# Moving a bias to GpSimd, a product to VectorE and key projections to other places in a fused attention and recurrence kernel

**Profile.** How to read it: one execution, slowest core, us unless ns; L and a number is a source line. 1 busy time by engine, 2 the same in 40 slices (tenths; PEclk the granted TensorE clock), 3 DMA queues, 4 the chain that set the end, 5 groups by cost and what they waited for, 6 DMA issues and landing times.

```text
span 192.2 us, 3555 instructions; the slowest of 8 cores (187.9 to 192.2 us)
## 1 busy us (share of the span) xinstructions
PE 170.9 (89%) x1258; PEld 136.6 (71%) x1258; DVE 113.6 (59%) x295; ACT 100.6 (52%) x288; POOL 34.6 (18%) x45
## 2 busy tenths in 40 slices
PE   7596899989999899999996999879869789699973
PEld 2585666657899797999975889748548636487942
DVE  4253998854501286869983674669995189932031
ACT  2153599952864275631273384517970459707610
POOL 8547000008000001617952000000000200000000
PEclk9789999999999999999999978999999999999999
DMA  5614579999990082000000000000000000000000
GB/s 115 209 43 123 148 186 302 296 329 334 341 373 13 0 331 109 0 3 2 0 3 0 2 0 3 0 0 0 0 0 3 0 2 3 2 3 0 0 0 27
DMA packets 5282, 15.88 MB, mean 83 GB/s; under 512 B 866, under 2 KB 3058, under 8 KB 4498
## 3 DMA queue, kind: packets, MB, share of 16 engines
q1 hardware_dynamic: 4832, 15.28, 24.7%
q10 hardware_dynamic: 434, 0.40, 0.8%
HBM read 14.94 MB, written 0.72 MB: 81 GB/s over the span
## 4 chain that ended last, share of the span: by engine, by line
PE 60%; DVE 16%; ACT 10%; issue 7%; DMA 3%; POOL 2%; POOLq 0%; DVEq 0%; ACTq 0%
PE bank L742 27%; PE bank L914 6%; ACT AREA L1214 5%; PE bank L894 5%; PE bank L749 5%; DMA X<-xT 3%; PE bank L710 2%; DVE AREA L1493 2%; PE bank L868 2%; PE bank L781 2%; PE bank L885 2%; DVE AREA L1496 1%; DVE bank L1588 1%; PE bank L826 1%; POOL QST L1758 1%
## 5 line engine op out<-in xcount | busy, mean ns | idle before, releaser
L742 PE MATMUL bank<-AREA,W 128*128 128x128 f32 x280 | 35.2, 282 | 0.6 <-DVE AREA L1520 0.6
L742 PEld LDWEIGHTS bank<-AREA,W 128*128 128x128 f32 x280 | 33.7, 197 | 2.4 <-DVE AREA L1520 1.1
L894 PE MATMUL bank<-CON,AREA 128*128 128x128 f32 x128 | 19.6, 278 | 4.2 <-ACT AREA L1214 4.1
L894 PEld LDWEIGHTS bank<-CON,AREA 128*128 128x128 f32 x128 | 14.0, 140 | 9.9 <-issue 9.3
L1171 ACT ACTIVATE Y<-AREA 128x256 f32<-128x256 f32 x12 | 5.0, 416 | 27.9 <-DVE AREA L1440 27.9
L1214 ACT ACTIVATE AREA<-AREA,NM 128x256 f32<-128x256 f32 x32 | 15.9, 501 | 6.2 <-DVE NM L1496 6.0
L742 PEld LDWEIGHTS bank<-Y,W 128*128 128x128 f32 x120 | 14.7, 191 | 5.4 <-issue 2.4
L742 PE MATMUL bank<-Y,W 128*128 128x128 f32 (+1 forms) x120 | 16.9, 294 | 1.5 <-issue 0.7
L1214 ACT ACTIVATE AREA<-bank,NM 128x256 f32<-128x256 f32 x32 | 14.8, 477 | 3.7 <-DVE NM L1484 3.7
L710 PE MATMUL bank<-IDLE 128*128 128x512 bf16 x48 | 14.4, 429 | 1.0 <-DVE IDLE L1328 1.0
L914 PE MATMUL bank<-AREA,VP 128*32 128x128 f32 (+1 forms) x192 | 14.8, 312 | 0.0
(11 more groups left out here) (190 smaller groups left out, 309.8 us busy)
## 6 DMA issues: line engine op xcount, KB each, us to landing
W<-wts SPq DMA_DIRECT2D x2, 2048.0 KB, 12.2
W<-wts SPq DMA_DIRECT2D x2, 768.0 KB, 15.1
W<-wts SPq DMA_DIRECT2D x1, 1536.0 KB, 27.7
W<-wts SPq DMA_DIRECT2D x1, 1280.0 KB, 20.3
W<-wts SPq DMA_DIRECT2D x1, 1152.0 KB, 17.4
W<-wts SPq DMA_DIRECT2D x1, 1024.0 KB, 24.3
W<-wts SPq DMA_DIRECT2D x2, 256.0 KB, 6.2
SP<-con SPq DMA_DIRECT2D x1, 512.0 KB, 15.0
```

Source lines behind the costliest of these rows:

```text
L742: last = pe.matmul(ps[:, mt * n:(mt + 1) * n], wt(name, kt, m0 + mt * P, m0 + (mt + 1) * P), rhs(kt), start=(kt == 0), stop=(kt == kts - 1))
L894: last = pe.transpose(ps[:, kt * S + i * R:kt * S + (i + 1) * R], PR[:, (BEFORE[k] + v) % HEADS, i, kt * P:(kt + 1) * P], ident)
```

**Old kernel.**

| | before |
|---|---|
| time, median of 3 | 192.37 us (191.9 to 192.62) |
| the profiled execution | 194.1 us, span of its slowest core 192.2 us (cores 187.9 to 192.2) |
| PE busy | 170.9 us, 89% of the span, 1258 matmuls |
| DVE busy | 113.6 us, 59% |
| ACT busy | 100.6 us, 52% |
| POOL busy | 34.6 us, 18% |
| chain that ended last | PE 60%, DVE 16%, ACT 10%, issue 7%, DMA 3%, POOL 2% |

**Task.**

```python
x = block0(x, ctx)      # LN, cross attention over 256 context rows, + residual; LN, gelu MLP, + residual
x = block1(x, ctx)      # RWKV: token shift, low-rank mixes, recurrence, group norm, gated output; then its FFN
x = block2(x, ctx)      # LN, self attention; LN, cross attention over ctx; LN, gelu MLP, each + residual
x = adapter(x, ctx)     # cross attention without norm, scaled by alpha, + residual

# block0, first residual          hidden = out @ cproj_w + cproj_b + residual
# block0, second residual         y = gelu(LN(hidden) @ fc_w + fc_b) @ proj_w + proj_b ; return hidden + y
# block1, token shift             sx = concat([state[:, 1:2] - xa[:, :1], xa[:, :-1] - xa[:, 1:]])   (second half: state[:, 0:1])
# block1, recurrence              out = einsum('bhi,bhij->bhj', r_t, u * (k_t v_t) + s) ; s = k_t v_t + w_t * s
# block2, cross attention         k, v = split(ctx @ w_kv + b_kv)
# adapter                         k = ctx @ w_k.T
```

**Modification.**

- The biases `o0_b`, `pr0_b` and `pr1_b` are added by GpSimd to the old rows (`residual_bias(i)`, i = 0, 1, 3; i = 2 is the former one), and VectorE adds old rows and product in one instruction for both tiles. VectorE waits for GpSimd before it does.
- `k3` is split into two halves of four matmuls: one stands in place of `warm 3` before `mixed 0 decay`, one in place of `busy 2, 0` in the scan.
- The second tile of the keys of attention 2, `k 2 1`, moves from the first MLP to the norm before the FFN, in place of `warm 3`; ScalarE drains it after the FFN's functions.
- The context row that precedes row 0 in the token shift is copied after the first stream's MLP output (and `rwkv_out`) and no longer in the norm.
- The bonus product is one VectorE instruction after the last scan step; before, ScalarE copied the sums out of PSUM and GpSimd multiplied.

```diff
 
     out = [("table", LOG_EXP), ("warm", 11)] + each(("center", 0)) + [("k", 0, 0), ("key_mask",), ("k_split", 0, 0)] + each(("rstd", 0))
     out += [("fold_bias", 0), ("bias_put", 0), ("k", 0, 1), ("k_split", 0, 1)] + split("q", 0) + [("masks",), ("q_stack", 0, 0), ("v", 0)]
+    out += [("residual_bias", 0)]
     out += attend(0, between={0: [("q_stack", 0, 1), ("v_put", 0)], 1: [("q_stack", 0, 2)], 3: [("q_stack", 0, 3)]})
-    out += norm(1, table=GELU, filler=[("k", 2, 0)])
-    out += mlp(0, meanwhile=[("k", 2, 1)])
-    out += norm(2, table=EXP_TANH, filler=[("v", 2)]) + each(("shift",)) + [("v_put", 2), ("k3",)] + each(("lora",)) + [("mean_weights",)]
+    out += norm(1, table=GELU, filler=[("k", 2, 0)]) + [("residual_bias", 1)]
+    out += mlp(0)
+    out += norm(2, table=EXP_TANH, filler=[("v", 2)]) + each(("shift",)) + [("v_put", 2)] + each(("lora",)) + [("mean_weights",)]
     decay, values, keys, receptance, gate = range(NMIX)
-    out += each(("lowrank", decay)) + [("lowrank", 0, keys)] + each(("mix", decay)) + [("warm", 3), ("mixed", 0, decay), ("lowrank", 1, keys), ("mixed", 1, decay)]
+    out += each(("lowrank", decay)) + [("lowrank", 0, keys)] + each(("mix", decay)) + [("k3", 0), ("mixed", 0, decay), ("lowrank", 1, keys), ("mixed", 1, decay)]
     out += each(("mix", values), ("mix", keys), ("mixed", values)) + [("decay",)] + each(("mix", receptance), ("lowrank", gate), ("mixed", keys), ("mix", gate))
 
-    during = {1: each(("mixed", receptance)), 2: [("mixed", 0, gate)], 3: [("ruk",)], 4: [("mixed", 1, gate)], 5: [("gate", 0)], 6: [("ruk_sum",), ("gate", 1), ("table", LOG_EXP)], 7: [("bonus",)],
-              8: [("busy", 2, 0)], 9: [("busy", 2, 1)]}
+    during = {1: each(("mixed", receptance)), 2: [("mixed", 0, gate)], 3: [("ruk",)], 4: [("mixed", 1, gate)], 5: [("gate", 0)], 6: [("ruk_sum",), ("gate", 1), ("table", LOG_EXP)],
+              8: [("k3", 1)], 9: [("busy", 2, 1)]}
     for m in range(STEPS + SCAN_LAG):
         out += [("spread", m)] * (m < STEPS) + [("scan", m)] + [("gather", m - SCAN_LAG - 1)] * (m > SCAN_LAG) + during.get(m, [])
     out += [("gather", STEPS - 1)]
-    out += each(("wkv",)) + each(("hcenter",)) + [("warm", 2)] + each(("hrstd",)) + [("fold_k3",)] + each(("rwkv_out",))
-    out += norm(3, table=SIGMOID, filler=[("fold_bias", 4), ("warm", 3)]) + each(("shift2",), ("ffn",)) + [("bias_put", 4)] + [("table", LOG_EXP)] + each(("ffn_out",))
+    out += [("bonus",)] + each(("wkv",)) + each(("hcenter",)) + [("warm", 2)] + each(("hrstd",)) + [("fold_k3",)] + each(("rwkv_out",))
+    out += norm(3, table=SIGMOID, filler=[("fold_bias", 4), ("k", 2, 1)]) + each(("shift2",), ("ffn",)) + [("bias_put", 4), ("late_keys",)] + [("table", LOG_EXP)] + each(("ffn_out",))
     out += norm(4, filler=[("fold_row",), ("row_put",), ("warm", 1)]) + [("pick", 0), ("k", 1, 0), ("q", 1, 0), ("burst", 1, 0, 4)]
     out += attend(1, own, {0: [("k", 1, 1), ("q", 1, 1), ("v", 1)], 2: [("fold_bias", 5), ("v_put", 1)], 3: [("burst", 1, 4, 4), ("bias_put", 5)], 9: [("pick", 1)]})
-    out += [("residual_bias",)] + norm(5, own) + [("q", 2, 0), ("burst", 2, 0, 4)]
+    out += [("residual_bias", 2)] + norm(5, own) + [("q", 2, 0), ("burst", 2, 0, 4)]
     out += attend(2, own, {0: [("q", 2, 1), ("warm", 4)], 1: [("warm", 3)], 2: [("warm", 2)], 3: [("burst", 2, 4, 4)]})
-    out += norm(6, own, table=GELU, filler=[("fold_v3",)]) + mlp(1, own)
+    out += norm(6, own, table=GELU, filler=[("fold_v3",)]) + [("residual_bias", 3)] + mlp(1, own)
     return out + [("warm", 3), ("adapt_scores",), ("warm", 4), ("adapt_turn",), ("warm", 3), ("adapt_out",)]
 
 
...
         first_state_done = sem("first_state_done")
         rstate_ready, last_rstate_ready = sem("rstate_ready"), sem("last_rstate_ready")
         wkv_added = sem("wkv_added")
-        usum_ready, ruk_ready, bonus_ready = sem("usum_ready"), sem("ruk_ready"), sem("bonus_ready")
+        usum_ready, ruk_ready = sem("usum_ready"), sem("ruk_ready")
         wkv_ready, hnorm_squared = per_stream("wkv_ready"), per_stream("hnorm_squared")
         hnorm_rstd, hnorm_scaled, gated = per_stream("hnorm_rstd"), per_stream("hnorm_scaled"), per_stream("gated")
         ffn_in, ffn_squared, ffn_gated = per_stream("ffn_in"), per_stream("ffn_squared"), per_stream("ffn_gated")
...
                 out = OT[:, :, s * R:(s + 1) * R]
                 if k:
 
-                    pe.wait_ge(*((picked, 2) if k == 1 else (residual_biased, 1)))
+                    pe.wait_ge(*((picked, 2) if k == 1 else (residual_biased, 3)))
                     pe.wait_ge(mean_weights_ready, 1)
                     mean = open_bank(("mean", s, k + 4))[:, 0:R]
                     for t in range(DT):
...
                 pe.wait_ge(ffn_squared[s], 1)
                 linear(("fv", s), "fv", lambda kt: MX[0][s][:, kt, :])
 
-            def adapter_keys():
-                linear(("k3",), "k3", lambda kt: C[:, kt, :], n=S)
+            def adapter_keys(mt):
+                linear(("k3", mt), "k3", lambda kt: C[:, kt, :], n=S, m0=mt * P, mts=1)
 
             def adapter_values(mt):
 
...
 
             def fold_keys():
 
-                pe.wait_ge(*emptied(("k3",)))
+                for mt in range(DT):
+                    pe.wait_ge(*emptied(("k3", mt)))
                 linear(("fold_k3",), "q3", lambda kt: K3[:, kt, :], n=S)
 
             def fold_values():
...
                 act.activation(first, ps[:, 0:n], ACT.Identity, bias=bias, scale=scale)
                 act.activation(whole_[:, tile, 0:n], ps[:, 0:n], ACT.Identity, bias=bias, scale=scale).then_inc(drain_sem(key), 1)
 
-            def keys(k, tile):
+            def late_keys():
+                keys(2, 1, late=True)
+
+            def keys(k, tile, late=False):
                 act.wait_ge(vectors_loaded, 16)
                 if k:
-                    if tile == 0:
+                    if tile == 0 or k == 2 and not late:
                         return
                     act.wait_ge(key_bias_ready, {2: 1, 1: 2}[k])
                     key = ("k", k, tile)
...
                 key = ("hvar", s)
                 inverse_root(key, rows_of(bank(key)), RSTD[s], E1[s], hnorm_rstd[s])
 
-            def bonus():
-                key = ("ruk",)
-                act.activation(BONUS, two(take(key)), ACT.Copy).then_inc(drain_sem(key), 1)
-
             def ffn(s):
                 act.activation(E1[s], rows_of(take(("fk", s))), ACT.Relu).then_inc(drain_sem(("fk", s)), 1)
                 act.activation(part(RR, s), rows_of(take(("fr", s))), ACT.Sigmoid).then_inc(drain_sem(("fr", s)), 1)
...
             def copied(name, out, scale=1.0):
                 act.activation(out[:, :, :], two(take((name,))), ACT.Copy, scale=scale).then_inc(drain_sem((name,)), 1)
 
-            def adapter_keys():
-                copied("k3", K3)
+            def adapter_keys(mt):
+                key = ("k3", mt)
+                act.activation(K3[:, mt, :], take(key)[:, 0:S], ACT.Copy).then_inc(drain_sem(key), 1)
 
             def adapter_values(mt):
                 if mt == DT - 1:
...
                 key = ("probsT3",)
                 act.activation(PT3, rows_of(take(key)), ACT.Copy).then_inc(drain_sem(key), 1)
 
...
                     dve.tensor_tensor(stream(Y, s), XC[s], RSTD[s][:, 0:1, :].to_broadcast([P, DT, R]), ALU.mult).then_inc(norm_scaled[s], 1)
 
             def normed(s, n):
-                if n in (2, 3) and s == 0:
-
-                    dve.tensor_copy(XA[:, :, 0:1], C[:, :, 3 - n:4 - n])
                 if scaled_by_scalar(s, n):
                     return
                 dve.wait_ge(norm_scaled[s], norms_before(n) + 1)
...
                 cols = slice(s * R, (s + 1) * R)
                 dve.tensor_tensor(OT[:, :, cols], two(long_bank)[:, :, cols], OT[:, :, cols], ALU.mult).then_inc(att_normed, 1)
 
-            def add_residual(key, bias, old, new):
-                ps = take(key)
-                for t in range(DT):
-                    last = dve.scalar_tensor_tensor(new[:, t, :], ps[:, t * R:(t + 1) * R], vcol(bias, t), old[:, t, :], ALU.add, ALU.add)
-                last.then_inc(drain_sem(key), 1)
+            def add_rows(key, old, new):
+                dve.tensor_tensor(new, rows_of(take(key)), old, ALU.add).then_inc(drain_sem(key), 1)
 
             def proj(s, k):
                 if k:
 
-                    dve.wait_ge(*((picked, 2) if k == 1 else (residual_biased, 1)))
+                    dve.wait_ge(*((picked, 2) if k == 1 else (residual_biased, 3)))
                     key = ("proj", s, k)
                     dve.tensor_tensor(residual_out[k](s), rows_of(take(key)), residual_in[k](s), ALU.add).then_inc(drain_sem(key), 1)
                     return
-                add_residual(("proj", s, k), f"o{k}_b", residual_in[k](s), residual_out[k](s))
+                dve.wait_ge(residual_biased, 1)
+                add_rows(("proj", s, k), residual_in[k](s), residual_out[k](s))
 
```

(40 more changed lines are left out.)

**Estimate beforehand.** Where the change acts, the prediction took the kernel as one chain through TensorE and short VectorE steps. 192.4 - 3.1 + 5.5 = 194.8 us, with 0.7 counted for the clock; predicted 195.5 us, range 193.0 to 198.0.

**After the run.** Change in run time: +2.6%.

The changed kernel took 197.26 us (197.07 to 198.31, four runs) against 192.5 us (191.9 to 193.34, four runs) for the kernel before on the same chip. The ratio is 1.0255, 95% interval 1.0202 to 1.0309: slower by 4.8 us. The profiled execution took 197.07 us, with a span of 195.2 us on its slowest core, which is core 3; the slowest core before was core 0. Some executions, of whatever kernel, were longer, most of them with the cores of one die at a lower granted clock, and the medians, spreads and ratios of this document leave out those and any other that is over 1.5% above the fastest of its kernel.

The account below looks back on a forecast made before the run.

Parts of the forecast that it names:

- The wait: At the first residual: VectorE waits for GpSimd's in-order list, additions ending near 49.85 us instead of beginning at 44.36; adds 5.5 us.
- The clock: Ahead of the MLP: TensorE idle for five microseconds may lower the granted clock; 0.7 us added as average over both outcomes.
- a third dip: Possible granted-clock drop ahead of the MLP, besides the two places before, which cost about 2.4 us at half speed or more each.
- The savings: On the chain through TensorE and VectorE: moved keys, moved k3, bonus, shorter residual additions and fewer warm matmuls; together 3.1 us.
- Keys out of the MLP: In the MLP's unbroken 15.44 us of TensorE work: the four matmuls of the moved keys leave, saving 1.03 us.
- k3 out of the way of the low-rank input: Ahead of the low-rank input: eight k3 matmuls leave; of their 2.1 us, 0.9 counted, since next work waits for VectorE.
- The bonus: End of the scan: freed of GpSimd's 1.27 us, but the last gather, delayed by half of k3, ends last; saves 0.6.
- Shorter residual additions and fewer products of zeros: At the residuals and before the FFN: shorter additions and fewer warm matmuls save about 0.6 us.
- The way that the prediction named to the other side: At the first residual: GpSimd's queue is through before the projection, so only the savings stay; 189.3 us, no separate chance given.

**Why the prediction was right in direction and where it was off.**

**The main cause.** The kernel became slower because the first bias was put behind work that waits for a late transfer. GpSimd takes its list in order, and the bias stood behind the copy of the spread matrix, the head sums and the mask terms. On the slowest core the matrix landed at 42.3 us, the bias was done 6.5 us later, and VectorE began its first residual at 48.80 us; without the wait it would have begun at about 42.6. With that bias alone back on VectorE the kernel took 191.0 us, with it on GpSimd ahead of the matrix 191.0, and with that bias on GpSimd as the only change 199.7 against 192.8. The Trainium skill, "PSUM — Partial Sum Buffer", section "Engine vs sequencer instructions", says that the queues of ScalarE, VectorE and GpSimd are strictly first in, first out. The timeline agrees, with the additions at 46.93 us right behind the second mask term at 45.77, although the rows could have been biased much earlier: the kernel with the bias ahead of the matrix makes them at 15.92 us.

**The wait, predicted at 5.5 us.** The prediction let the bias end at 49.85 us and the residual, ready at 44.36, wait for it. The direction and the step were right. Between the slowest cores of the two profiled executions it measured 4.44: the matrix landed at 42.32 instead of 43.18, and the two additions took 1.83 us instead of 2.1. On the core that waited it was 6.2, since that core had its projection ready 1.8 us before the one from which the prediction was worked out. The landings differ from core to core (38.5 to 42.6 us over the eight), the wait follows the landing, and the slowest core sets the time; the prediction had no term for that. In time, wait and clock together are 6.2 to 6.5 us: 197.26 against 191.0 without them, and 3.35% for that bias alone. The prediction's 5.5 and 0.7 make 6.2.

**The clock, counted at 0.7 us as an average.** The prediction left open whether a third dip would come ahead of the MLP. It came on seven of eight cores. On the slowest, TensorE idled for 5.84 us, the granted clock went to 0.50, and the stretch from the residual to the MLP took 6.25 us instead of 4.95, with some of the lower clock still in the MLP, which took 0.34 us more than at the upper clock: 1.6 us in all. But the kernel before had a dip of its own before the FFN on six of eight cores, worth 1.3 us on the slowest, and the changed kernel on one. So in the difference of the slowest cores the two nearly cancel. That the change removed this one is not shown: with the first bias as the only change it was also gone on six of eight cores, with the first bias back on VectorE it was there on one, and with half of k3 outside the ring on five. The dip before the FFN, on core 0 of the kernel before, in windows of two microseconds (behind the length of the window stands TensorE's busy time; the granted clock is third from the end):

```profile
110.00:112.00 2.00, 1.75 (x14) 1.53 (x14) 0.73 (x2) 1.51 (x5) 0.00 (x0) 1.00 0.00 0
112.00:114.00 2.00, 2.00 (x15) 1.67 (x15) 1.96 (x9) 1.28 (x4) 0.00 (x0) 0.77 0.00 0
114.00:116.00 2.00, 2.00 (x9) 1.69 (x8) 1.97 (x8) 1.29 (x2) 0.00 (x0) 0.50 0.00 0
```

The Trainium skill, "TensorE: Matmul & The Clock Gate", section "What's actually happening", says that the throttled state is the default and activity releases it. The dip ahead of the MLP agrees: the clock went to 0.50 with TensorE idle and was back at 1.00 by 56 us, after TensorE had worked again. The dip before the FFN does not show it: TensorE was busy for 1.75 us of the window from 110 to 112, and for all of the two windows behind it. What brings that one on, on some cores and not on others, stays open.

**The savings, predicted at 3.1 us, measured at 1.5.** This was the weak part. The terms are read from the stages of the two profiled executions, each at the upper clock; none of them but the bank was tested by itself. With the wait gone, the totals give the savings as 1.8 us (191.0 against 192.8).

- Keys out of the MLP, 1.03 predicted: the stage to the MLP's residual went from 11.89 to 11.09, 0.80.
- k3 out of the way of the low-rank input, 0.9 predicted: VectorE's first mix came 11.74 us after the MLP's residual instead of 12.54, 0.80. But it was given back within 10 us. The half of k3 that replaced products of zeros takes a PSUM bank from the ring of seven, which those did not, and shifts every bank behind it by one. Two groups of products now opened banks that VectorE had not yet drained, and the way from the first mix to the first spread product grew from 9.11 to 10.14 us, by 1.03. With that half written to a bank outside the ring it was 9.11 again.
- The bonus, 0.6 predicted: 0.76. The product now lies under the last gather, as the timeline of the changed kernel shows:

```profile
105.80 1.07 PE L1023 MATMUL bank<-QST,CON 128*128 128x256 f32 x4
105.89 0.68 DVE L1609 TENSOR_TENSOR AREA<-bank,AREA 128x512 f32<-128x512 f32 x1
106.98 0.76 DVE L1614 TENSOR_TENSOR AREA<-bank,AREA 128x256 f32<-128x256 f32 x2 [0.41 <-PE bank L1023]
```

  VectorE makes the product at 105.89 beside the gather at 105.80, and the sum at 106.98 waits for TensorE alone. Before, GpSimd's 1.27 us ended last.
- Shorter residual additions and fewer products of zeros, 0.6 predicted: the last residual gave 0.12, part of the rest is in the 0.80 of the mixes, and the stage before the FFN, at 11.03 us on undisturbed cores of both, gave nothing.

**The step that was off** is the savings on k3 and its bank: the prediction counted 0.9 us for the matmuls that moved and nothing for the bank that they take with them, and the two came to a loss of 0.2. The way that the prediction named to the other side, a bias that is through before the projection, gave 191.0 us and not the 189.3 that the full savings would have made.

**How near the number was.** The forecast was +3.1 us (3.1 saved, 5.5 for the wait, 0.7 for the clock); the medians moved by 4.8. Between the two profiled executions the sum is +3.3, and that this is near the forecast is luck: the savings were smaller by 1.65, the wait by 1.06, since the slowest core before was late, and the clock by 0.35, since a dip elsewhere was gone. By the totals the loss was sized well (6.2 to 6.5 us for 6.2), and the savings that fell short, 1.5 to 2.0 us for 3.1, are most of the rest.

**What to carry to other kernels.**

An engine that is idle for 80% of the span is idle somewhere in particular: before giving it a job on the path, read what its list waits for just ahead of that place, and put the job before that wait if its data allow. Here the same two instructions cost 6 us behind a transfer and nothing that the times show in front of it. And a product that replaces a filler in a ring of buffers moves the slot of everything behind it; check which slots the next groups open and who drains those last.

**What was not expected of the hardware.**

A dip of the clock was expected to belong to a kernel, and it differed between cores of one execution. The same code before the FFN ran at the upper clock on some cores (11.03 us) and with a dip on others (12.3 to 12.7 us, once 14.3) in one execution: six of eight cores in the kernel before, one in the changed one, two with the first bias alone, three with 22 products of zeros in an earlier idle stretch, and five with half of k3 outside the ring. A gain or loss of about 1.3 us on one core between two kernels should therefore be looked up in the granted clock first.

The landing of one 512 KB transfer differed by 4 to 5 us between the cores of one execution (38.3 to 43.5 us before), and the core on which it was last was another one from run to run.
